# Attention statistics taken two units at a time, with a later output stage

**Profiler page.** One profiled execution on the slowest core, in us unless ns is written; L12 is line 12 of the kernel. 1 busy time (PEld: TensorE's weight loads), 2 busy tenths in 40 slices (PEclk: granted clock), 3 DMA queues, 4 the chain that ended last, 5 costly groups with the idle time before them and its releaser, 6 DMA issues.

```text
span 10772.0 us, 126506 instructions; the slowest of 8 cores (10678.9 to 10772.0 us)
## 1 busy us (share of the span) xinstructions
PE 5187.3 (48%) x40602; PEld 3088.8 (29%) x41089; DVE 4419.7 (41%) x7938; ACT 2651.1 (25%) x5690; POOL 1252.5 (12%) x2309
## 2 busy tenths in 40 slices
PE   4654463625663636446373653523444444412664
PEld 1343242402242424334242432211221112211221
DVE  3261442522244525144351524254343333387443
ACT  2152533521134435253352525100000000000000
POOL 0030321300012303032130303000000000000000
PEclk9886786957887868678796767666776667755888
DMA  2101202022202020110202111112222222222333
GB/s 84 47 27 57 61 19 71 5 74 94 63 24 67 13 75 25 59 58 22 71 9 78 34 38 63 59 67 72 80 81 77 77 77 80 79 73 69 102 102 95
DMA packets 241120, 654.70 MB, mean 61 GB/s; under 512 B 26976, under 2 KB 27488, under 8 KB 228192
## 3 DMA queue, kind: packets, MB, share of 16 engines
q1 hardware_dynamic: 185184, 445.24, 13.3%
q10 hardware_dynamic: 55296, 201.35, 6.2%
HBM read 596.15 MB, written 50.33 MB: 60 GB/s over the span
## 4 chain that ended last, share of the span: by engine, by line
PE 34%; DMA 28%; DVE 20%; ACT 7%; issue 7%; DVEq 3%; ACTq 0%; SPq 0%; another core or an unknown queue 0%; POOL 0%; PEldq 0%; POOLq 0%
PE fps L978 5%; PE fps L993 4%; DMA wabs<-wuT 4%; DMA wabs<-wgT 4%; DMA wabs<-wdT 4%; DMA f32a<-wgT 3%; DMA f32a<-wuT 3%; DMA f32a<-wdT 3%; ACT pt_hl L568 3%; PE sc L589 2%; DVE pt_hl L571 2%; PE sc L390 2%; PE sc L392 2%; PE sc L394 2%; PE sc L411 2%
## 5 line engine op out<-in xcount | busy, mean ns | idle before, releaser
L978 PE MATMUL fps<-wgq,xqfm 128*128 128x512 bf16 x2007 | 493.7, 410 | 1166.9 <-DVE wuq L964 1164.2
L527 POOL TENSOR_TENSOR p_l<-p_f,p_h 128x512 bf16<-128x512 f32 x768 | 886.6, 1154 | 560.5 <-ACT p_f L515 519.1
L173 PE MATMUL pt<-ident_s,ln_h 128*128 128x128 bf16 x768 | 97.1, 306 | 1705.6 <-ACT ln_h L158 1705.6
L589 PE MATMUL sc<-v_h,pt_hl 128*128 128x128 bf16 x3072 | 573.3, 223 | 556.1 <-ACT pt_hl L568 304.1
L497 POOL TENSOR_SCALAR bi_p<-m_run,gates_s 128x1 f32<-128x1 f32 x768 | 205.8, 268 | 4736.3 <-DVE m_run L487 4704.2
L270 ACT ACTIVATE wabs<-wabs 128x1024 f32<-128x1024 f32 x384 | 405.6, 1056 | 1035.2 <-DMA wabs<-wuT 347.8
L390 PE MATMUL sc<-lnf_h,wk_h 128*128 128x128 bf16 x3072 | 611.7, 239 | 66.5 <-ACTq L183 66.5
L1135 PE MATMUL dps<-bf_wd,hqfm 128*128 128x512 bf16 x2007 | 479.2, 384 | 316.8 <-DVE bf_wd L1125 254.5
L978 PEld LDWEIGHTS fps<-wgq,xqfm 128*128 128x128 bf16 x2048 | 211.5, 104 | 1448.7 <-issue 1277.9
L392 PE MATMUL sc<-lnf_l,wk_h 128*128 128x128 bf16 x3072 | 611.8, 239 | 0.0
L394 PE MATMUL sc<-lnf_h,wk_l 128*128 128x128 bf16 x3072 | 609.5, 239 | 0.0
(11 more groups left out here) (157 smaller groups left out, 12478.9 us busy)
## 6 DMA issues: line engine op xcount, KB each, us to landing
wabs<-wgT ACTq DMA_DIRECT2D x128, 512.0 KB, 3.7
wabs<-wuT ACTq DMA_DIRECT2D x128, 512.0 KB, 3.7
wabs<-wdT ACTq DMA_DIRECT2D x128, 512.0 KB, 3.7
f32a<-wgT SPq DMA_DIRECT2D x256, 256.0 KB, 2.8
f32a<-wuT SPq DMA_DIRECT2D x256, 256.0 KB, 2.8
f32a<-wdT SPq DMA_DIRECT2D x256, 256.0 KB, 3.2
x_sb<-x_kv SPq DMA_DIRECT2D x48, 1024.0 KB, 4.8
wof<-wo SPq DMA_DIRECT2D x64, 512.0 KB, 3.8
```

Of the source, the lines that this page charges most:

```text
L527: a_pl.inc(GP.tensor_tensor(p_l[:, ps * CH:(ps + 1) * CH], p_f[:, ps * CH:(ps + 1) * CH], p_h[:, ps * CH:(ps + 1) * CH], op=OP.subtract))
L589: TE.matmul(sc_ps[b][:, :128], pth, vh, start=(k == 0), stop=False)
L978: last = TE.matmul(pb[:, :], xqfm[:, k * NTOK + tt * 128: k * NTOK + (tt + 1) * 128], wgq[:, k * 512:(k + 1) * 512], start=(k == 0), stop= ...
```

**Starting point.**

| what | us |
|---|---|
| time, median of 2 runs (10796.32 to 10797.33) | 10796.82 |
| the profiled execution's own time | 10773.02 |
| its span, slowest core (all cores 10678.9 to 10772.0) | 10772.0 |
| TensorE matmul busy / VectorE busy | 5187.3 / 4419.7 |
| ScalarE busy / GpSimd busy | 2651.1 / 1252.5 |
| L483 VectorE row maximum, 768 times, mean 682 ns | 523.8 |
| L487 VectorE running maximum, 768 times, mean 643 ns | 493.9 |
| L527 GpSimd `p_l`, 768 times, mean 1154 ns | 886.6 |

**Computes.**

```python
x = x + attn(layernorm(x), wq, wk, wv, wo)     # 16 heads of 128, 4 key/value heads, causal
x = x + ffn(layernorm(x), w_gate, w_up, w_down)  # ternary weights, 8-bit activations
# attention, one chunk of keys after another, with running maximum m, sum s, output o:
scores = scale * q @ kc.T            # masked on the diagonal
new_max = max(m, scores.max(-1))
exp_new = exp(scores - new_max)
scale_prev = exp(m - new_max)
new_sum = scale_prev * s + exp_new.sum(-1)
new_out = scale_prev * o + exp_new @ vc
```

**Patch.** The statistics of two neighbouring units are done together, in the cycle of the odd unit, with one drain and one semaphore increment for both. The offsets grow by one from the statistics to the product with V; the output update keeps offset 6 and is issued behind the product of the same unit.

```diff
         def st_stats(i):
-            wai(VE, M["sc"][u])
-            wai(VE, M["vb"].get(u - 64))
+            if i % 2 == 0:
+                if i != n - 1:
+                    return
+                pair = (i,)
+            else:
+                pair = (i - 1, i)
+            wai(VE, M["sc"][u0 + pair[-1]])
+            wai(VE, M["vb"].get(u0 + pair[0] - 64))
...
-            VE.reduce_max(cmx[:, ucs], sc_ps[b][:, :], axis=AX)
+            for j in pair:
+                u = u0 + j
+                b = u % NB
+                VE.reduce_max(cmx[:, j:j + 1], sc_ps[b][:, :], axis=AX)
             VE.drain()
-            a_sc[1].inc(VE.scalar_tensor_tensor(mo, cmx[:, ucs], gate_col, mi,
-                                                op0=OP.add, op1=OP.max))
-            M["cm"][u] = (a_sc[1], a_sc[1].n)
+            for j in pair:
...
+                last = VE.scalar_tensor_tensor(mo, cmx[:, uc:uc + 1], gate_col, mi,
+                                               op0=OP.add, op1=OP.max)
+            a_sc[1].inc(last)
+            for j in pair:
+                M["cm"][u0 + j] = (a_sc[1], a_sc[1].n)
...
         for cyc in range(n + 7):
-            for off, fn in ((6, st_oupd), (5, st_evac), (5, st_av), (4, st_plo),
-                            (4, st_trans), (3, st_exp), (2, st_mbias), (1, st_stats),
+            for off, fn in ((6, st_evac), (6, st_av), (6, st_oupd), (5, st_plo),
+                            (5, st_trans), (4, st_exp), (2, st_stats), (3, st_mbias),
                             (0, st_scores)):
```

More of the change, by code:

```diff
@@ L471, in st_stats @@
         def st_stats(i):
[L472 to L476, removed]
-            wai(VE, M["sc"][u])
-            wai(VE, M["vb"].get(u - 64))
-            if step == 0:
-                VE.tensor_tensor(sc_ps[b][:, :], sc_ps[b][:, :],
-                                 masks_s[:, q * CH:(q + 1) * CH], op=OP.add)
+            if i % 2 == 0:
[6 more added lines that the diff above has]
+            wai(VE, M["vb"].get(u0 + pair[0] - 64))
+            if step == 0:
+                for j in pair:
+                    u = u0 + j
+                    b = u % NB
+                    q, h = divmod(j, H)
+                    VE.tensor_tensor(sc_ps[b][:, :], sc_ps[b][:, :],
+                                     masks_s[:, q * CH:(q + 1) * CH], op=OP.add)
                 VE.drain()
-            VE.reduce_max(cmx[:, ucs], sc_ps[b][:, :], axis=AX)
+            for j in pair:
+                u = u0 + j
+                b = u % NB
+                VE.reduce_max(cmx[:, j:j + 1], sc_ps[b][:, :], axis=AX)
             VE.drain()
-            mi = m_run[:, par_in * 64 + uc: par_in * 64 + uc + 1]
-            mo = m_run[:, par_out * 64 + uc: par_out * 64 + uc + 1]
-            a_sc[1].inc(VE.scalar_tensor_tensor(mo, cmx[:, ucs], gate_col, mi,
-                                                op0=OP.add, op1=OP.max))
-            M["cm"][u] = (a_sc[1], a_sc[1].n)
+            last = None
+            for j in pair:
+                uc = j
+                mi = m_run[:, par_in * 64 + uc: par_in * 64 + uc + 1]
+                mo = m_run[:, par_out * 64 + uc: par_out * 64 + uc + 1]
+                last = VE.scalar_tensor_tensor(mo, cmx[:, uc:uc + 1], gate_col, mi,
+                                               op0=OP.add, op1=OP.max)
+            a_sc[1].inc(last)
+            for j in pair:
+                M["cm"][u0 + j] = (a_sc[1], a_sc[1].n)
         def st_mbias(i):
```

**Predicted.** VectorE's order set the pace before; afterwards a closed loop through GpSimd, TensorE, ScalarE and VectorE takes 7.2 us per two units against 5.08. 384 pairs x 2.1 us is +810 us: 11,610 us, range 11,300 to 11,950.

**After the run.** Slower: a run takes 7.6% more time than it did.

The changed kernel takes 11,539.33 us (median of 11 runs, 11,491.2 to 11,588.92) beside 10,743.48 us of the kernel before (median of 10, same chip). The ratio is 1.0756, 95% interval 1.0716 to 1.0796: 7.6% slower, about 812 us on 10,743 by the ratio and 796 us by the medians.

A forecast was written before the change was run, and what follows sets the result against it.

The forecast's parts named there:

- the loop: Attention, once per two units: paired statistics, GpSimd bias and subtraction, transposes, eviction, PV matmuls, output update, next statistics; 7.2 us against 5.08.
- The sum of the loop: Durations of hops, bias, subtraction, transposes, eviction, matmuls, update with denominator, row maxima and maximum updates: 7.2 us for two units.
- The terms that were only estimated: In attention: eight transposes about 0.75 us, estimated from the twelve matmuls, and two maximum updates about 0.3 us.
- VectorE would lose its stalls and gain nothing by it: VectorE's stall beside GpSimd's subtraction (running maximum 1.20 us) goes, but VectorE will then be waiting anyway.
- that risk: TensorE busy about half of the time; a fall of its clock would lengthen transposes and matmuls, up to about 12,000 us.
- the path through GpSimd: Paired statistics release GpSimd's bias, the next low-part subtraction stands behind it; all 2.1 us a pair on the path, +810 us.
- The way to the other side: Engines slide, no closed loop; removing stalls of about 1.2 us leaves 3.9 us a pair, about 10,370 us; chance of faster 0.06.

**Why the prediction was right.**

- **Main cause.** The change put the output update into the cycle of its own product with V, and the paired statistics behind that update on VectorE. VectorE takes its instructions in order, so the statistics of later units wait for a product that in turn depends on earlier statistics: the loop closes once per pair and takes 7.15 us at the full granted clock, where a pair took 5.08 us. With the statistics alone moved ahead of the update, the kernel took 10,687.8 and 10,746.1 us, against 11,539.3 us for the changed kernel and 10,741.5 us for before. With the update alone moved one cycle later (and the scores with it), the ratio to before was 1.0027 (0.9976 to 1.0077). Either move opens the loop, and either gives the whole loss back as far as these runs can tell, though both keep the pairing. The PSUM page of the Trainium skill (PSUM — Partial Sum Buffer, section "Engine vs sequencer instructions") says that the queues of ScalarE, VectorE and GpSimd are strictly first in, first out; by that rule the trace agrees, the row maxima standing behind an update that waited 2.78 us.
- **The sum of the loop.** The prediction added a hop, two bias instructions, the subtraction, transposes, eviction, product, update and statistics to 7.2 us (its terms give 7.26); the trace has 7.14 us. The terms that were only estimated held too: 0.91 us from the end of the subtraction to the eviction (0.95 predicted), 0.35 us for two running maxima (0.3 predicted). Two row maxima take 1.28 us together, not 1.36.
- **VectorE would lose its stalls and gain nothing by it.** The longest running maximum, which had been held beside GpSimd's subtraction, fell from 1.20 to 0.22 us and VectorE's busy time by 443 us, while the kernel took 7.6% longer.
- **The total is closer than its parts, and that is partly luck.** The prediction had +810 us as 384 pairs at 2.1 us; the ratio gives +812 us and the medians 796. On the same core (core 1) of the two profiled executions, attention ends at 6,602 us before and 7,461 us after, +859 us, and the rest takes 28 us less. The first step of a query block, which also adds the mask, grew from 198.5 to 298.2 us, while other steps grew by some 70 us (172.6 to 242.8 us for the last): a step with masks lost some 30 us more, because its row maxima stand behind the mask additions on VectorE, and these then lie on the loop too; the sum left them out. In the attention stretch that was read the mean granted clock was 0.92, and 0.98 before (1.00 is 2.4 GHz, and the lower level of 1.2 GHz is half of that); a pair took 7.70 us at 0.78, where the clock was at the lower level for part of it, and 7.15 us at 1.00. The prediction had named that risk; it added about 0.3 us to the mean pair (7.45 us).
- **What the prediction had incomplete.** It put the whole loss on the path through GpSimd, which needs the paired statistics. With the new order and offsets but the statistics of one unit at a time the kernel still took 11,295.1 us. Between cores of the same mean clock that is some 420 us above before, about half of the loss (780 us in the same comparison). A second, shorter loop is there, through TensorE's order: the product waits for VectorE's eviction, the transposes stand behind the product, and ScalarE's eviction and the next product and update follow, 6.05 to 6.35 us a pair. Pairing lengthens the stretch of statistics and makes the path through GpSimd the longer one, by 0.47 us: with half of the subtraction left out the pair fell from 7.15 to 6.68 us, and the transposes no longer waited for it. So of the 2.07 us that a pair lost at the full clock, the way through GpSimd accounts for 0.47; the other 1.60 us stay when it is no longer the longer way, because both loops run through the output update and the statistics behind it.
- **The way to the other side that it named** (if the loop does not close and the stalls go, 10,370 us; 1.2 us on each of 384 pairs would give some 10,340) was too low. With the statistics moved ahead or the update a cycle later, a pair took about 5.2 us, not 3.9: VectorE is held beside GpSimd's subtraction again, now at the denominator (1.03 us where 0.21 us is undisturbed), and waits for scores (0.73 us) or products (1.19 us).

**What to carry to other kernels.**

In a software pipeline of in-order engines, look at what stands behind an instruction that waits: if it waits for a result of its own cycle, it holds all later work of its engine, and if that later work leads back to the awaited result, the cycle takes the sum of the chain, however idle the engines are. Before an order is changed, follow each engine's list once round and add up the chain that returns to its start; here that gave 7.2 us for the 7.14 us measured. Look for the second-longest chain too: to shorten the longest gains only the difference, here 0.47 us of 2.07. An instruction that waits for a result of its own cycle goes behind those that start a chain; here that one move took the kernel from 11,539.3 us back to 10,687.8 and 10,746.1 us.

**What the runs showed of the hardware.**

Two of VectorE's instructions, the running maximum and the denominator update, read two tensors in SBUF and none in PSUM. They were held while GpSimd subtracted, to the end of that instruction: the running maximum took up to 1.20 us in place of 0.22 us, the denominator update 1.03 us in place of 0.21 us, both ending with the subtraction. The row maximum (675 to 693 ns over all 768 before the change) and the output update (332 to 350 ns), which read scores or the product from PSUM, never were, although the output update also reads a tensor in SBUF. The SBUF page of the Trainium skill (SBUF — State Buffer, section "SBUF: two separate sides") says that a VectorE instruction with two SBUF inputs and a GpSimd instruction that reads SBUF take a shared port in turn, each for its whole length; by that rule the trace agrees. The records do not show which of the two came first: the running maximum of 1.20 us is recorded 0.03 us ahead of the subtraction that held it (6521.39 and 6521.42 us). What was not expected is that the stall moves rather than goes: with the statistics out of GpSimd's way, the denominator update met it instead (349.2 us over all 768 with the statistics moved ahead, 506.0 us with the update a cycle later, 295.4 us before the change).
